# A decoder layer on one core: two exponentials placed ahead of K's copies, and another order of the work ahead of step 2

### Which function is being tuned?

```python
# 1. quantised "self-attention": for each token, the 16 heads attend to one another
q, k, v = bitlinear(x, wq), bitlinear(x, wk), bitlinear(x, wv)       # rms norm, 8-bit rows, ternary weights
scores = jnp.einsum('bshd,bstd->bsht', q, k) / Dh ** 0.5             # per token: 16 x 16 heads, Dh = 8
ctx = jnp.einsum('bsht,bstd->bshd', softmax(scores), v)
ctx = jnp.swapaxes(ctx, 1, 2).reshape(B, S, D)                       # rows mix heads and tokens
x1 = x + bitlinear(ctx, wo)

# 2. cross-attention to 1500 context rows in each sequence, 16 heads, key mask
Q = norm(x1) @ Wq + bq;  K, V = ctx_1024 @ Wkv + bkv
attn = softmax(where(mask, -inf, Q @ K.T * scale))
x2 = x1 + (attn @ V) @ Wo + bo

# 3. mixture of 8 experts, the best 2 of each token, hidden size 448
p = softmax(norm(x2) @ router.T);  top 2, weights renormalised
out = x2 + sum_e combine[:, e] * ((silu(h @ w_gate[e]) * (h @ w_up[e])) @ w_down[e])
```

### What does the change do?

It alters the tables that set the order, and one item of ScalarE's. A new item "e" stands ahead of K1 and K2 in the table of the ordinary steps (3 and later). There ScalarE runs the exponential of the next stage at once, and not at the beginning of that stage. The lists ahead of step 0, the chain's links of the following chunks, and the extra links of steps 0 to 2 get another order: tile 0's reductions, softmax and sums ahead of K0 and of the router weights (W3), its store and load (st, ld) next to each other and ahead of K's parts (S, P), and in the second list the output rows and Q's units of tile 0 ahead of most of sequence 1's T and K. In the steady chain w0 and w1 of a chunk's first tile, l1, gN, gQ and the parts of Q come one to three stages later. The normalisation of finished rows (Y, Yp, Yn, RN, RT, RL) is spread out over more stages, and the routing of the first 12 tiles (RQ to RM, and the scatters RS0) comes later, the scatters mostly in step 30.

```diff
--- before.py
+++ after.py
@@ -88,7 +88,7 @@
 
 
 RINGED = ("T", "K", "V", "m", "M", "O", "A", "gX", "gq", "gY", "gW", "gN", "gQ", "Y", "RT", "RL", "RM")
-PER_STEP = set("CDVTKSPEBbNOARMWm")
+PER_STEP = set("CDVTKSPEBbNOARMWme")
 MAXIMA = [(n, g, u) for n in range(B) for g in range(G) for u in range(MT)]
 
 
@@ -100,9 +100,9 @@
     "m m K0 A",
     "m m T1 P0_0 + S0",
     "m m V2 P1_0",
-    "m m T2 K1",
+    "m m T2 e K1",
     "m m P0_1 + S1",
-    "m m M1 K2",
+    "m m M1 e K2",
     "m m R1 P1_1 P0_2",
     "m m + S2",
     "m m P1_2 D",
@@ -140,12 +140,12 @@
 CHAIN = {
     -9: {1: "a0 a1 pa", 2: "a2", 3: "a3", 11: "a4", 12: "a5"},
     -8: {2: "gX"},
-    -7: {1: "gq_0", 6: "w0_0", 10: "s1_0 w1_0"},
-    -6: {1: "s2_0", 2: "s3_0", 3: "x_0", 5: "y0_0", 6: "y1_0", 9: "y2_0 o0_0", 10: "y3_0", 12: "o1_0 st_0"},
+    -7: {1: "gq_0", 8: "w0_0", 11: "w1_0", 12: "s1_0"},
+    -6: {2: "s2_0 s3_0", 3: "x_0", 5: "y0_0", 6: "y1_0", 9: "y2_0 o0_0", 10: "y3_0", 12: "o1_0 st_0"},
     -5: {1: "gq_1", 5: "w0_1", 8: "s1_1", 9: "w1_1", 12: "s2_1"},
     -4: {1: "s3_1", 2: "x_1", 5: "y0_1", 6: "y1_1", 9: "y2_1 o0_1", 10: "y3_1", 12: "o1_1 st_1"},
-    -3: {2: "ld", 4: "q0", 5: "q1 pq", 6: "q2 q3", 8: "gY", 9: "gW", 10: "l0 pl l1", 12: "gN"},
-    -2: {1: "gQ", 2: "sp0 sp1 qc"}}
+    -3: {2: "ld", 4: "q0", 5: "q1 pq", 6: "q2 q3", 8: "gY", 9: "gW", 11: "l0 pl l1"},
+    -2: {0: "gN", 2: "gQ", 3: "sp0 sp1 qc"}}
 CHAIN_3 = {
     -6: {1: "a0 a1 pa", 2: "a2", 3: "a3", 4: "a4", 6: "a5 gX", 8: "gq_0", 9: "w0_0", 10: "w1_0", 11: "gq_1"},
     -5: {1: "s1_0", 2: "s2_0 s3_0 x_0", 4: "y0_0 y1_0", 7: "y2_0", 8: "y3_0 o0_0", 11: "o1_0 st_0 w0_1", 12: "w1_1"},
@@ -154,25 +154,24 @@
 
 
 FIRST = {
-    -2: "C a0.0 a1.0 pa.0 a2.0 a3.0 W0 W1 a4.0 W2 a5.0 gX.0 gq.0_0 Z w0.0_0 w1.0_0 T0 K0 T1 T2 K1 K2 D W3 a0.1 a1.1 pa.1 s1.0_0 s2.0_0 "
-        "s3.0_0 x.0_0 P0_0 P0_1 P0_2 y3.0_0 y0.0_0 y1.0_0 y2.0_0 a2.1 a3.1 o0.0_0 o1.0_0 st.0_0 a4.1 S0 P1_0 ld.0 S1 P1_1 S2 P1_2 "
-        "a5.1 gX.1 gq.1_0 w0.1_0 w1.1_0 a0.2 a1.2 pa.2",
-    -1: "V0 V1 V2 q0.0 q1.0 pq.0 q2.0 T0 q3.0 K0 gY.0 s1.1_0 gW.0 T1 l0.0 pl.0 l1.0 K1 gN.0 s2.1_0 gQ.0 sp0.0 sp1.0 qc.0 T2 S0 s3.1_0 x.1_0 "
-        "m m m m K2 D a2.2 a3.2 a4.2 y0.1_0 y1.1_0 y2.1_0 a5.2 y3.1_0 m m m m P0_0 P0_1 P0_2 P1_0 S1 P1_1 S2 P1_2 m m m m gX.2 gq.2_0 o0.1_0 "
-        "m m m m o1.1_0 st.1_0 m m m m ld.1 m m m m w0.2_0 w1.2_0"}
+    -2: "C a0.0 a1.0 pa.0 a2.0 a3.0 W0 W1 a4.0 W2 a5.0 gX.0 gq.0_0 Z w0.0_0 w1.0_0 T0 s1.0_0 s2.0_0 s3.0_0 x.0_0 K0 T1 T2 a0.1 a1.1 pa.1 "
+        "y3.0_0 y0.0_0 y1.0_0 y2.0_0 K1 K2 o0.0_0 o1.0_0 st.0_0 ld.0 D P0_0 P0_1 P0_2 S0 P1_0 S1 P1_1 S2 P1_2 W3 a2.1 a3.1 a4.1 a5.1 gX.1 gq.1_0 "
+        "a0.2 a1.2 pa.2",
+    -1: "V0 V1 V2 q0.0 q1.0 pq.0 q2.0 q3.0 gY.0 T0 w0.1_0 gW.0 l0.0 pl.0 l1.0 gN.0 T1 w1.1_0 gQ.0 sp0.0 sp1.0 qc.0 T2 K0 s1.1_0 "
+        "m m m m s2.1_0 s3.1_0 x.1_0 K1 m m m m K2 y0.1_0 y1.1_0 y2.1_0 y3.1_0 a2.2 a3.2 m m m m a4.2 a5.2 D P0_0 P0_1 P0_2 S0 o0.1_0 "
+        "m m m m o1.1_0 st.1_0 ld.1 P1_0 S1 P1_1 m m m m gX.2 gq.2_0 S2 P1_2 m m m m w0.2_0 w1.2_0"}
 
 EXTRA = {
-    0: {0: "s1.2_0 s2.2_0 s3.2_0", 1: "x.2_0 y0.2_0 y1.2_0", 2: "q0.1 q1.1 pq.1 gq.2_1", 3: "q2.1 y2.2_0 y3.2_0", 4: "q3.1 gY.1 o0.2_0",
-        5: "gW.1 o1.2_0 st.2_0 w0.2_1 w1.2_1", 6: "l0.1 pl.1", 7: "l1.1 gN.1 s1.2_1", 8: "s2.2_1 gQ.1", 9: "sp0.1 s3.2_1 x.2_1",
-        10: "sp1.1 qc.1 y0.2_1 y1.2_1 y2.2_1 y3.2_1", 12: "o0.2_1"},
-    1: {0: "o1.2_1 st.2_1 ld.2", 5: "q0.2 q1.2 pq.2", 6: "q2.2", 7: "q3.2", 8: "gY.2", 9: "gW.2", 10: "l0.2 pl.2", 11: "l1.2",
-        12: "gN.2"},
-    2: {0: "gQ.2 sp0.2 sp1.2 qc.2"},
-    10: {7: "Y0", 9: "Yp0 Yn0", 11: "RN0 RT0"}, 11: {1: "RL0"},
-    18: {7: "Y1", 9: "Yp1 Yn1", 11: "RN1 RT1"}, 19: {1: "RL1"},
-    26: {7: "Y2", 9: "Yp2 Yn2", 11: "RN2 RT2"}, 27: {1: "RL2", 2: "RQ0 RX0", 4: "RA0", 6: "RB0", 9: "RC0", 11: "RM0", 12: "RS0_0"},
-    28: {1: "RS0_1 RS0_2", 2: "RS0_3", 7: "RS0_4 RS0_5 RS0_6 RS0_7"}, 29: {5: "RS0_8 RS0_9 RS0_10 RS0_11"},
-    30: {10: "XW0 XW2"},
+    0: {0: "s1.2_0 s2.2_0 s3.2_0", 1: "x.2_0 q0.1 q1.1 pq.1 q2.1 q3.1 gq.2_1", 2: "y0.2_0 y1.2_0", 3: "gY.1 y2.2_0 y3.2_0", 4: "gW.1 o0.2_0",
+        5: "l0.1 pl.1 l1.1 o1.2_0 st.2_0", 6: "w0.2_1 w1.2_1", 7: "gN.1 s1.2_1", 8: "s2.2_1 gQ.1", 9: "sp0.1 sp1.1 s3.2_1 x.2_1",
+        10: "qc.1 y0.2_1 y1.2_1 y2.2_1 y3.2_1", 12: "o0.2_1"},
+    1: {0: "o1.2_1 st.2_1 ld.2", 5: "q0.2 q1.2 pq.2", 6: "q2.2 q3.2", 8: "gY.2", 9: "gW.2", 10: "l0.2 pl.2 l1.2"},
+    2: {0: "gN.2", 1: "gQ.2", 2: "sp0.2 sp1.2 qc.2"},
+    11: {5: "Y0", 9: "Yp0"}, 12: {3: "Yn0 RN0", 5: "RT0", 7: "RL0"},
+    19: {5: "Y1", 9: "Yp1"}, 20: {3: "Yn1 RN1", 5: "RT1", 7: "RL1"},
+    26: {5: "Y2", 9: "Yp2"}, 27: {2: "Yn2 RN2", 4: "RT2", 6: "RL2", 8: "RQ0 RX0", 10: "RA0"},
+    28: {1: "RB0", 2: "RC0", 5: "RM0"}, 29: {11: "RS0_0 RS0_1"},
+    30: {0: "RS0_2 RS0_3 RS0_4 RS0_5 RS0_6 RS0_7 RS0_8 RS0_9 RS0_10 RS0_11", 10: "XW0 XW2"},
     31: {1: "XW1", 2: "Y3 Yp3", 3: "Yn3 RN3 RT3", 4: "RL3 RQ1 RX1", 5: "RA1 RB1", 6: "RC1 RM1", 8: "RS1_0 RS1_1", 9: "RS1_2"},
     B: {KT: "Y4 Yp4 Yn4 RN4 RT4 RL4 RQ2 RX2 RA2 RB2 RC2 RM2 RS2_0"}}
 
@@ -186,7 +185,7 @@
         return 0 <= w + 1 < B
     if kind in ("O", "A", "E"):
         return 0 <= w - 1 < B
-    if kind in ("B", "b"):
+    if kind in ("B", "b", "e"):
         return 0 <= w < B
     return True
 
@@ -236,7 +235,7 @@
             elif name[0] in "YRX":
                 head, _, u = name.partition("_")
                 items.append((head.rstrip("0123456789"), (int(head[-1]), int(u)) if u else (int(head[-1]),)))
-            elif name[0] in "CDVTKSPEBbNOAWZ":
+            elif name[0] in "CDVTKSPEBbNOAWZe":
                 if wanted(name[0], w):
                     items.append((name[0], tuple(int(x) for x in name[1:].split("_") if x)))
             else:
@@ -899,10 +898,13 @@
             for w in STEPS:
                 for k, items in enumerate(PLAN[w]):
                     kt = k - 1
-                    if 0 <= w < B and kt > 0:
+                    if 0 <= w < B and kt > 0 and ("e", ()) not in PLAN[w][k - 1]:
                         exponentials(w, kt)
                     for kind, i in items:
-                        item(kind, w, i)
+                        if kind == "e":
+                            exponentials(w, kt + 1)
+                        else:
+                            item(kind, w, i)
 
             def turn_slots(j):
                 act.wait_ge(xsT_mm, j + 1)
```

### Where does the old version spend its time?

One profiled execution on the slowest core, in us unless ns is written; L12 is line 12 of the kernel. 1 busy time (PEld: TensorE's weight loads), 2 busy tenths in 40 slices (PEclk: granted clock), 3 DMA queues, 4 the chain that ended last, 5 costly groups with the idle time before them and its releaser, 6 DMA issues.

```text
span 1278.2 us, 38842 instructions
## 1 busy us (share of the span) xinstructions
PE 996.6 (78%) x16092; PEld 591.5 (46%) x16092; DVE 793.9 (62%) x1725; ACT 644.5 (50%) x1007; POOL 641.5 (50%) x650
## 2 busy tenths in 40 slices
PE   2255878888788879888887788888898977739993
PEld 1213444444445445545554455455454544416662
DVE  2565667767577677767767776666757655334443
ACT  3213345556466556656665466566555454513331
POOL 2656445564655565455556455655542553136651
PEclk9757678889999999989999999899989798859997
DMA  8433233233444343435443434344433336201113
GB/s 161 128 81 89 50 106 108 61 105 100 115 108 123 94 131 98 118 86 135 118 111 96 124 102 120 91 121 120 119 105 105 91 81 175 67 15 41 38 36 94
DMA packets 158783, 126.70 MB, mean 99 GB/s; under 512 B 59447, under 2 KB 153040, under 8 KB 158610
## 3 DMA queue, kind: packets, MB, share of 16 engines
q1 hardware_dynamic: 150834, 119.54, 34.9%
q0 software_dynamic: 3264, 4.20, 1.3%
q10 hardware_dynamic: 4512, 0.49, 0.4%
HBM read 38.39 MB, written 5.50 MB: 34 GB/s over the span
## 4 chain that ended last, share of the span: by engine, by line
PE 45%; DVE 24%; DMA 8%; POOL 7%; issue 7%; ACT 6%; ACTq 1%; SPq 1%; POOLq 0%; DVEq 0%
DVE mthird L1490 14%; PE PS L976 9%; PE PS L1009 7%; PE PS L1016 6%; PE PS L1035 5%; PE PS L959 5%; DMA scr_ctx<-cx 4%; PE PS L1190 3%; ACT probs L802 3%; PE PS L1161 2%; PE PS L1170 2%; ACT kpart L831 2%; PE PS L1000 2%; DMA Kst<-kpart 1%; PE PS L1179 1%
## 5 line engine op out<-in xcount | busy, mean ns | idle before, releaser
L1490 DVE TENSOR_REDUCE mthird<-PS 120x1 f32<-120x500 f32 x768 | 479.4, 672 | 282.6 <-PE PS L1035 280.8
L802 ACT ACTIVATE probs<-PS 125x896 f32<-125x896 f32 x384 | 346.3, 922 | 64.4 <-PE PS L959 63.3
L976 PE MATMUL PS<-probs,V 125*17 125x112 f32 x6144 | 239.9, 278 | 54.3 <-ACT probs L802 53.3
L1035 PE MATMUL PS<-Kst,Qs 62*56 62x500 bf16 x1536 | 204.5, 421 | 62.0 <-DVE mthird L1490 32.7
L710 POOL TENSOR_TENSOR K<-K,kpart 128x512 f32<-128x512 f32 x96 | 111.3, 1160 | 263.6 <-ACT kpart L831 263.6
L976 PEld LDWEIGHTS PS<-probs,V 125*17 125x17 f32 x6144 | 133.4, 101 | 165.5 <-ACT probs L802 80.5
L959 PE MATMUL PS<-Qs,Kst 64*128 64x56 bf16 x6144 | 153.6, 189 | 1.4 <-issue 1.4
L959 PEld LDWEIGHTS PS<-Qs,Kst 64*128 64x128 bf16 x6144 | 109.9, 96 | 82.5 <-issue 78.9
L1009 PE MATMUL PS<-ctxT,Wk 128*128 128x512 f32 x192 | 117.8, 699 | 37.7 <-DVE mthird L1490 24.8
L830 ACT ACTIVATE K<-PS,bias 128x512 f32<-128x512 f32 x96 | 66.0, 687 | 146.1 <-PE PS L1009 142.9
L1016 PE MATMUL PS<-Wv,ctxT 128*125 128x128 f32 x768 | 123.8, 313 | 0.1
(11 more groups left out here) (211 smaller groups left out, 1022.0 us busy)
## 6 DMA issues: line engine op xcount, KB each, us to landing
Kst<-kpart SPq DMA_DIRECT2D x576, 128.0 KB, 2.5
cbuf<-ctx SPq DMA_DIRECT2D x32, 750.0 KB
Qs<-qpart SPq DMA_DIRECT2D x42, 56.0 KB, 3.2
Kst<-ones SPq DMA_DIRECT2D x6, 384.0 KB
wd<-w_down SPq DMA_DIRECT2D x1, 1792.0 KB, 11.9
wu<-w_up SPq DMA_DIRECT2D x1, 1792.0 KB, 14.1
wg<-w_gate SPq DMA_DIRECT2D x1, 1792.0 KB, 8.0
back<-scr_pair SPq DMA_DIRECT2D x8, 224.0 KB, 3.6
```

The costliest lines, as they stand in the source:

```text
L802: nc.scalar.activation(probs[:, kt % 2], PS[0:KP, 2 * (kt % 2):2 * (kt % 2) + 2, 0:4 * PC], ACT.Exp, scale=SCALE).then_inc(probs_ready, 1)
L976: last = nc.tensor.matmul(PS[32 * c:32 * c + VC, 4, r * PC:(r + 1) * PC], V[:, b % 2, kt, j, :], pr[:, j * PC:(j + 1) * PC], start=(kt == ...
L1035: last = nc.tensor.matmul(bk[a * SIDE:a * SIDE + S, 0:GK].rearrange("q (k p) -> q k p", p=KP), Qs[side, c % 2, j, at:at + S], Kst[side, n ...
L1490: v.tensor_reduce(mthird[:, u, g:g + 1], bk[0:MP, 0:GK], AX.X, ALU.max).then_inc(max_taken, 1)
```

### What were the times without the change?

| what | value |
|---|---|
| median of 3 runs | 1284.71 us (1283.01 to 1294.35) |
| the profiled execution: its own time | 1280.07 us |
| the profiled execution: span of the core | 1278.2 us |
| TensorE matmul (PE) busy | 996.6 us, 78% |
| VectorE (DVE) busy | 793.9 us, 62% |
| ScalarE (ACT) busy | 644.5 us, 50% |
| GpSimd (POOL) busy | 641.5 us, 50% |
| mean granted TensorE clock | 0.89 |

### Did it help?

The edit saved 4.2% of the run time.

| | before | after |
|---|---|---|
| median | 1286.46 us (4 runs, 1283.01 to 1294.35) | 1233.30 us (4 runs, 1225.73 to 1241.93) |
| profiled execution: its own time, span | 1280.07, 1278.2 us | 1234.82, 1233.0 us |
| ratio after / before | | 0.9581, 95% interval 0.9502 to 0.9659 |

The account below looks back on a forecast made before the run. In the steady steps TensorE was taken to set the pace, with VectorE's maxima close behind. The sum was 1284.7 - 19 (exponentials) - 5 (start) = 1261 us, range 1240 to 1283.

Parts of the forecast that it names:

- I count none: Later routing scatters, moved to a step without K's parts, and shifted chain links: no gain or loss entered in the sum.
- about 1 us: Shifted chain links: what they were said to cost or bring, left out of the sum.
- The start: Ahead of step 0: tile 0's chain first starts the first maxima's matmuls some 12 us earlier; 5 us kept to step 2.
- The exponentials: Steady steps: exponentials run before K's copies, removing up to 44.8 us of TensorE's waits; 19 us counted as gain.
- The discount for new waits: Steady steps: part of the freed 44.8 us turns into waits for VectorE; a bit less than half, 19 us, kept.
- The other side: Every step: later K1, K2 copies and moved links add about 0.6 us waits, start gains nothing: 1303 us; slower by over 1%: 0.10.

Follow-up runs that it names:

- the late links alone: The kernel before with only the late extra links moved (norms spread out, routing of the first 12 tiles later, its scatters mostly in step 30): 1270.08 us, ratio 0.9865.

### Why was the prediction wrong?

The prediction took 24 us off: 19 us for the exponentials that run ahead of K1's and K2's copies, 5 us for the start, none for the moved steady links and the later scatters; it doesn't mention the norms of finished rows, which were spread out. The measured gain is 53 us (ratio 0.9581, 0.9502 to 0.9659). It has no single cause, and the largest share, 24.3 us, comes from the parts counted as nothing. Four parts, each alone on the kernel before, took these times off it, and the product of their ratios is 0.9591:

| part | predicted | measured alone |
|---|---|---|
| exponentials ahead of K's copies | 19 us | 13.9 us, ratio 0.9881 (0.9830 to 0.9932) |
| lists ahead of step 0 and steps 0 to 2 | 5 us | 12.7 us, ratio 0.9901 (0.9872 to 0.9930) |
| steady links of the chain | 0 | 8.8 us, ratio 0.9938 (0.9907 to 0.9969) |
| late norms, routing, scatters | 0 (norms not mentioned) | 15.6 us, ratio 0.9865 (0.9802 to 0.9928) |

**The step that failed** is "I count none" for the moved links and the late scatters. Those two parts are worth 24.3 us together, nearly half of the result and most of what the prediction missed. It gave the moved links "about 1 us" without a row, and it named the scatters' new place without pricing what they stood in front of. The trace of before had that: three runs of eight scatters, some 10 us of GpSimd each, stood in its order between groups of K. In the last one, from 1052.49 to 1062.17 us, ScalarE's copy of the next group was ready at 1057.82 us and waited 4.4 us for GpSimd, and TensorE waited 2.7 and 2.8 us for K's rows behind the second and third run. With only the scatters moved to where no part of K is left, the kernel took 5.4 us less, and steps 26 to 31 took 139.8 us where the old late tables took 145.9 to 147.6. The rest of the late part, about 10 us, was not located. Of the steady links the runs show that they gain, and only in part how. With them alone, TensorE waited 7.9 us for K's rows in the 23 steps from the end of step 3 to the end of step 26 (called steps 3 to 26 here), where three kernels with the old tables in these steps waited 10.1, 12.6 and 20.4 us. Its waits for VectorE's maxima stayed within the old spread (41.0 us, 40.4 to 44.2), and 7.5 us of new waits for GpSimd's normalised rows came in. Why the sum is a gain stays open.

**The start** was right in mechanism and too small in size. The prediction expected the first maxima about 12 us earlier, and with the new lists alone they started 11.9 us earlier (66.26 us, not 78.11). It then kept only 5 us, for fear of GpSimd and VectorE being busy up to step 2. But ScalarE's copy that closes step 0 came at 140.4 us where the old lists had 149.4 to 151.4, and that of step 2 at 217.7 where they had 227.3 to 228.5, so 10 us are kept in the traces and 12.7 us (9 to 16 by the ratio) in the times.

**The exponentials** were right in mechanism and the term was near. TensorE's wait for them fell from 38.6 to 0.3 us in steps 3 to 26. The discount for new waits (19 us kept of 44.8) was somewhat too mild when the part stood alone: of 36 us of waits removed, 10.5 to 13 us of time were won there. What came back for certain is 12 us of waits for the last maxima of a sequence (12.5 us, 0.4 before); that they had been in time before only because TensorE was late is likely but not shown. The waits for K's rows were 21.1 us, 12.6 before, but kernels without this part had 10.1 to 20.4 us. Taking this part out of the whole change cost 17.1 us, so the predicted 19 is inside what the runs allow.

**The other side**, later copies that make TensorE or GpSimd wait for banks and parts in every step, for 1303 us, did not come about as a loss. With the exponentials moved alone, TensorE's waits for a copy of K in these steps were 0.6 us, as before. Later parts of K may have cost something: with everything else moved, the waits for K's rows were 5.7 us without the exponentials ahead and 15.3 us with them, one trace each.

The wait for the exponentials came from ScalarE's order. The Trainium skill (TensorE: Matmul & The Clock Gate, Part 1, the paragraph on engine queue depths) gives ScalarE and VectorE a strictly first-in, first-out queue. By that rule an instruction whose inputs are there still waits behind one that isn't ready, and the trace of before agrees: the exponential with scores ready at about 588.6 us started at 592.0 us, behind the two copies of K1, the first of which could start only at 590.85. These are lines of the kernel before; the last matmuls of the scores come first.

```profile
588.20 0.38 PE L959 MATMUL PS<-Qs,Kst 64*128 64x56 bf16 x16
...
590.85 0.69 ACT L830 ACTIVATE K<-PS,bias 128x512 f32<-128x512 f32 x1 [0.74 <-PE PS L1009]
...
592.00 1.73 ACT L802 ACTIVATE probs<-PS 125x896 f32<-125x896 f32 x2
```

**TensorE's clock** goes with part of the time, and the prediction had no term for it. These are the same steps 3 to 26 of before, of the exponentials alone, and of after: stretch, its length, busy time of PE, PEld, DVE, ACT, POOL, granted clock, DMA share, GB/s.

```profile
259.50:971.35 711.85, 601.71 (x11104) 352.90 (x11106) 494.05 (x1049) 423.53 (x641) 378.29 (x371) 0.95 0.41 111
```

```profile
260.58:961.92 701.34, 604.58 (x11104) 356.03 (x11106) 494.37 (x1048) 422.85 (x640) 379.31 (x372) 0.94 0.41 113
```

```profile
252.84:934.94 682.10, 590.62 (x11111) 347.55 (x11112) 488.24 (x1044) 423.81 (x640) 381.17 (x372) 0.96 0.42 115
```

The matmuls are nearly the same, yet TensorE is busy 601.7, 604.6 and 590.6 us with them. Of the 29.8 us between the traces of before and after, 11.1 us are shorter matmuls at a higher granted clock (0.96, not 0.95) and 18.7 us are idle time. Two more kernels with the old tables in these steps were busy 607.0 and 611.1 us at 0.94 and 0.93, so much of the clock's share changes from one execution to the next.

The clocks of all executions say more than one trace. In 31 runs of the kernel before the mean granted clock lay between 0.868 and 0.891 and the time between 1279.3 and 1298.1 us, on the whole the longer the lower the clock; a straight line through them gives 6 us for 0.01. The mean over the runs was 0.880 before and 0.901 after, so by that line some 12 of the 53 us go with the clock, an estimate. Of the parts alone, the exponentials had 0.883, the steady links 0.886, the start 0.887 and the late part 0.890: by the same estimate 1.5, 3, 4 and 6 us of their gains. The runs don't say how much of that is fewer gaps that keep the clock up, and how much is a clock that differs for another reason.

That a gap may cost twice shows in the kernel after: TensorE stood still for 2.24 us up to 572.30 us, in a wait for K's rows. The granted clock was 1.00 before, and 0.66 on average from 572.2 to 577 us (0.50 from 574 to 577).

```profile
560.00:572.00 12.00, 9.12 (x195) 5.64 (x195) 6.67 (x13) 9.61 (x15) 8.83 (x9) 1.00 0.45 117
572.20:577.00 4.80, 4.08 (x43) 1.55 (x43) 1.58 (x4) 1.55 (x3) 3.51 (x4) 0.66 0.44 119
577.00:583.00 6.00, 4.69 (x128) 2.63 (x124) 5.70 (x10) 2.69 (x4) 2.61 (x3) 0.99 0.54 136
```

```profile
572.30 0.40 PE L1037 MATMUL PS<-Kst,Qs 62*56 62x500 bf16 x4 [2.24 <-DMA Kst<-kpart]
...
573.47 1.84 PE L1011 MATMUL PS<-ctxT,Wk 128*128 128x512 f32 x2 [0.62 <-DVE mthird L1492]
```

The two K matmuls at 573.47 us took 1.84 us, and 1.13 us at full clock at 566.95 us. The Trainium skill (TensorE: Matmul & The Clock Gate, Part 1) says that "the default state is throttled, and activity releases the throttle"; the fall from 1.00 to 0.66, a mix of its levels of 2.4 and 1.2 GHz, after a gap agrees with that. No run here separates the clock from the waits.

**The baseline** misled a little too. The trace of before is of an execution of 1280.07 us, at the quick end of runs with medians of 1285 to 1286 us. Against it, any part looks 5 or 6 us smaller than in the comparison of medians.

### What carries over to other kernels?

In a kernel whose engines all walk one table, price every moved item and not only the conspicuous one: ask for each what it stands in front of in its engine's order, and who waits for that. A long run of instructions that nobody needs soon (here runs of eight scatters of 1.2 us each) belongs behind the last producer that somebody does need, even if its engine is only half busy. When a wait of TensorE goes away, expect only part of it in the time if the next wait is close behind (here 13.9 us of 36 for the exponentials alone, 17.1 of 34 with the rest in place); and don't read a part's worth from one trace when like tables differ by 6 us from one execution to the next.

### What did the runs show of the hardware that was not expected?

In the kernel after TensorE stood still for 4.8 us inside one group of score matmuls, up to 1031.57 us, in step 30, and the profile shows nothing that it waited for. With the late links alone it was 5.65 us, with the scatters alone 2.6 us, and 1.4 us before. From the kernel after:

```profile
1022.16 7.23 SPq L594 DMA_DIRECT2D wu<-w_up  x1
...
1031.57 0.32 PE L961 MATMUL PS<-Qs,Kst 64*128 64x56 bf16 x6 [4.79 <-issue]
```

In that step of the kernel after the scatters and the load of the experts' weights run at the same time, so the scatters' new place may give back a few microseconds there. The place alone does not set it, as the gap was 2.6 us and 5.65 us with the scatters in the same place. Its cause is open.
